# Masked graph attention with residual layer norm: another cut of the segments, column values spread by products, and a tail in halves

### What does this kernel compute?

```python
def reference(x, adj, entity_embs, W, a):       # x 8192x64, adj 8192x8192 int32, entity_embs 8192x64
    Wh, We = x @ W, entity_embs @ W             # W 64x64
    scores = (Wh @ a[:64, 0])[:, None] + (We @ a[64:, 0])[None, :]     # s_n + t_m
    e = where(scores > 0, scores, 0.2 * scores)
    e = where(adj > 0, e, -9e15)
    h = softmax(e, axis=1) @ entity_embs + x
    return layernorm(x + elu(h))                # over the 64 features, eps 1e-5
```

### What was edited?

- Segments of 2, 6, 10, 21 and 26 tiles; 25 tiles in place of 34 get their guard by a product; the adjacency arrives in pieces cut at the segments' ends and at a list of cuts, and the first segment is one piece.
- t is found in two parts (39 and 26 tiles) in place of three (20, 20, 25). The second part is worked out at tile 26.
- s, least t, a and beta are spread over the partitions by products whose stationary operand is a column, broadcast, and whose moving operand is the identity. The diagonal matrices that VectorE made for this are gone (`spread_diag`, `a_rep`).
- Every segment's beta now goes through PSUM and a ScalarE copy into `beta_row`, and the products that add it have one row (K = 1).
- Sums are turned with `is_transpose`; eviction of acc and of the denominators are two steps.
- The end: h, exp, y and the statistics in two halves; the inverse root by Ln and Exp on ScalarE with a Newton step on VectorE in place of GpSimd's power.

```diff
-SEGMENTS = [5, 5, 10, 20, 25]
-ON_ACT = [1, 1, 1, 0.75, 0.4]
-LEADS = [2, 2, 3, 5]
-ROW_TILES = [5, 5, 10, 8, 6]
-T_TILES = [0, 20, 40]
+SEGMENTS = [2, 6, 10, 21, 26]
+ON_ACT = [0.7, 1, 1, 0.8, 0.5]
+LEADS = [1, 4, 2, 5]
+ROW_TILES = [2, 4, 10, 6, 3]
+T_TILES = [0, 39]
+T_AT = [0, 26]
-ENT_AFTER_PIECE = [0, 0, 4]
+CUTS = [2, 4, 10, 19, 26, 33, 38]
+ENT_AFTER_PIECE = [0, 1]
-RELU_AHEAD = 3
-BETA_AT = 3
-ENT_SUM_AT = 48
+RELU_AHEAD = 2
+BETA_AT = 2
+ENT_SUM_AT = 51
...
-        USES = [(S8, 0), (LARGEST, 0)]
-        BETA_USES = {max(FIRST[s] - LEADS[s - 1] + BETA_AT, FIRST[s - 1]): s for s in WITH_ROW}
+        USES = [(S8, 0), (LARGEST, 0), (BETA, 0)]
+        BETA_USES = {min(FIRST[s] - LEADS[s - 1] + BETA_AT, FIRST[s] - 1): s for s in range(1, S)}
...
             sp.dma_start(w_in, W).then_inc(small_in[0], 16)
-            for c in range(2):
-                sp.dma_start(a_in[:, c:c + 1], a[c * F:(c + 1) * F, :]).then_inc(small_in[1 + c], 16)
...
-            pool.wait_ge(guard_step, GUARD_STEPS * S)
+            pool.wait_ge(beta_made, S)
             sum_tiles()
-            pool.wait_ge(var_made, 1)
-            nc.gpsimd.tensor_tensor(stat[:, 1, :], stat[:, 0, :], minus_half[:], ALU.pow).then_inc(rstd_made, 1)
...
             def keep_beta_row(s, slot):
-                act.wait_ge(beta_spread, WITH_ROW.index(s) + 1)
-                nc.scalar.activation(beta_row[P // 2:P, :], z[P // 2:P, slot, 0], ACT.Copy).then_inc(beta_row_made, 1)
+                act.wait_ge(beta_spread, s + 1)
...
+                nc.scalar.activation(beta_row[P // 2:P, s % 2], z[P // 2:P, slot, 0], ACT.Copy).then_inc(beta_row_made, 1)
...
+            act.wait_ge(var_made, 1)
+            nc.scalar.activation(stat[:, 1, :], stat[:, 0, :], ACT.Ln).then_inc(log_made, 1)
+            act.wait_ge(log_made, 1)
+            nc.scalar.activation(stat[:, 1, :], stat[:, 1, :], ACT.Exp, scale=-0.5).then_inc(rstd_made, 1)
...
             pe.wait_ge(s_made, 1)
-            for half in range(HALVES):
-                mm = pe.matmul(z[:, 0, half], ones[:], s8_diag[:, half_cols(half)], start=True, stop=True)
+            for b in range(RB):
+                mm = pe.matmul(scores(0)[:, b * P:(b + 1) * P], s8_col[:, b:b + 1].broadcast_to([P, P]), ident[:],
+                               start=(b % CB == 0), stop=(b % CB == CB - 1), is_transpose=True)
...
             def spread_beta(s, slot):
                 pe.wait_ge(beta_made, s + 1)
-                for half in range(HALVES):
-                    at = 2 * P // 4 + half * P // 4
-                    mm = pe.matmul(z[at:at + P // 4, slot, 0], ones_bf[:, 0:P // 4], beta_diag[:, s % 2, half_cols(half)],
-                                   start=True, stop=True)
+                for b in range(RB):
+                    at = (2 + b // CB) * P // 4
+                    mm = pe.matmul(z[at:at + P // 4, slot, 0, b % CB * P:(b % CB + 1) * P],
+                                   beta[:, s, b:b + 1].broadcast_to([P, P // 4]), ident_bf[:],
+                                   start=(b % CB == 0), stop=(b % CB == CB - 1))
...
                 if by_row:
                     for half in range(HALVES):
-                        mm = pe.matmul(z[:, slot, half], ones_bf[:], beta_diag[:, s % 2, half_cols(half)],
+                        at = (2 + half) * P // 4
+                        mm = pe.matmul(z[:, slot, half], ones_bf[at:at + 1, :], beta_row[at:at + 1, s % 2, :],
                                        start=False, stop=True, skip_group_check=True)
...
                 for c in range(CB):
                     mm = pe.matmul(z[:, slot, 0, c * P:(c + 1) * P], acc_sb[:, c * P:(c + 1) * P], ident[:],
-                                   start=(c == 0), stop=(c == CB - 1))
+                                   start=(c == 0), stop=(c == CB - 1), is_transpose=True)
...
-                spread_diag(beta_diag[:, s % 2], ident_bf, beta[:, s, :]).then_inc(beta_made, 1)
...
-                    if next_part is not None and i == SEGMENTS[s] - CHUNK:
+                    if next_part is not None and k == T_AT[next_part]:
                         steps_to_guard.append((find_t, (next_part,)))
...
-            then(nc.vector.tensor_tensor(h.rearrange(blocks_of, h=HALVES), ... ALU.mult))
-            nc.vector.tensor_tensor(h, h, num, ALU.add).then_inc(h_made, 1)
+            for b in range(RB):
+                at = b % CB * P + b // CB * F
+                ins = nc.vector.scalar_tensor_tensor(out=h[:, b, :], in0=z[:, last, 0, at:at + F], scalar=scale[:, S - 1, b:b + 1],
+                                                     in1=num[:, b, :], op0=ALU.mult, op1=ALU.add)
+                if b % CB == CB - 1:
+                    ins.then_inc(h_made, 1)
...
-            then(nc.vector.tensor_tensor(y, y, mean_var[:, :, 0:1].broadcast_to([P, RB, F]), ALU.subtract))
-            nc.vector.tensor_tensor(res, y, stretch(rstd), ALU.mult).then_inc(res_made, 1)
+            then(nc.vector.scalar_tensor_tensor(out=stat[:, 2, :], in0=rstd, scalar=-0.5, in1=rstd, op0=ALU.mult, op1=ALU.mult))
+            then(nc.vector.tensor_tensor(stat[:, 2, :], stat[:, 2, :], var, ALU.mult))
+            then(nc.vector.scalar_tensor_tensor(out=rstd, in0=stat[:, 2, :], scalar=1.5, in1=rstd, op0=ALU.add, op1=ALU.mult))
+            for b in range(RB):
+                ins = nc.vector.tensor_scalar(res[:, b, :], y[:, b, :], mean_var[:, b, 0:1], stat[:, 1, b:b + 1],
+                                              ALU.subtract, ALU.mult)
```

More of the change, by code:

```diff
@@ L63, in build_program @@
     FIRST = [sum(SEGMENTS[:s]) for s in range(S + 1)]
-    assert FIRST[S] == KT and all(f % CHUNK == 0 for f in FIRST)
+    assert FIRST[S] == KT and min(SEGMENTS[2:]) > 2
     T_PARTS = T_TILES + [KT]
@@ L73, in build_program @@
                 for q in range(PARTS)]
-    T_STEPS = [sum(2 * len(T_BLOCKS[r]) + 2 for r in range(q)) for q in range(PARTS + 1)]
+    T_STEPS = [sum(2 * len(T_BLOCKS[r]) + 1 for r in range(q)) for q in range(PARTS + 1)]
     assert S <= FIRST[2]
@@ L90, in build_program @@
         pairs += -(-SEGMENTS[s] // 2)
[L91 to L96, removed]
+    cuts = sorted(set(range(0, KT + 1, CHUNK)) | set(FIRST) | set(CUTS))
+    PIECES = list(zip(cuts, cuts[1:]))
     PIECE_OF = [next(q for q, (at, end) in enumerate(PIECES) if at <= k < end) for k in range(KT)]
@@ L426, in keep_sums @@
                                      ).then_inc(sums_kept, 1)
+            for c in range(2):
+                act.dma_start(a_in[:, c:c + 1], a[c * F:(c + 1) * F, :]).then_inc(small_in[1 + c], 16)
+            nc.scalar.preload_act_table_set("natural_log_exp_and_others")
             act.wait_ge(dve_consts, 1)
@@ L433, in _ @@
             act.wait_ge(s8_kept, 1)
-            for u in range(2, RELU_AHEAD):
-                relu(u)
+            for u in range(RELU_AHEAD):
+                if USES[u][0] == TILE and BY_ACT[USES[u][1]]:
+                    relu(u)
             for u, (kind, q) in enumerate(USES[:-1]):
+                evicts = kind == TILE and SEG[q] > 0 and q == FIRST[SEG[q]] + EVICT_AT
                 if kind == TILE:
@@ L447, in _ @@
                         relu(u + RELU_AHEAD)
-                if kind == TILE and SEG[q] > 0 and q == FIRST[SEG[q]] + EVICT_AT:
-                    evict(SEG[q] - 1)
+                if evicts:
+                    evict_den(SEG[q] - 1)
                 if kind == TILE and q == FIRST[S - 1] + JOIN_AT - 2:
@@ L453, in _ @@
                     nc.scalar.activation(scale[:], scale[:], ACT.Exp).then_inc(scale_made, 1)
-            evict(S - 1)
-            act.wait_ge(h_made, 1)
-            nc.scalar.activation(e_h, h, ACT.Exp).then_inc(elu_made, 1)
+            evict_den(S - 1)
+            for part in range(2):
+                act.wait_ge(h_made, part + 1)
+                nc.scalar.activation(e_h[:, in_part(part)], h[:, in_part(part)], ACT.Exp).then_inc(elu_made, 1)
+            act.wait_ge(var_made, 1)
+            nc.scalar.activation(stat[:, 1, :], stat[:, 0, :], ACT.Ln).then_inc(log_made, 1)
+            act.wait_ge(log_made, 1)
+            nc.scalar.activation(stat[:, 1, :], stat[:, 1, :], ACT.Exp, scale=-0.5).then_inc(rstd_made, 1)
         @block.tensor
@@ L592, in _ @@
                     if q + 1 == KT:
+                        for k in range(KT - LAG, KT - 1):
+                            if ENDS_PAIR[k]:
+                                pe.wait_ge(probs_made, k + 1)
+                                add_up(k)
+                        pe.wait_ge(probs_made, KT)
+                        add_up(KT - 1)
                         for k in range(KT - LAG, KT):
-                            if ENDS_PAIR[k] and k + 1 == KT:
-                                pe.wait_ge(probs_made, KT)
-                                add_up(k)
                             weigh(k)
-                            if ENDS_PAIR[k] and k + 1 < KT:
-                                add_up(k)
                 elif kind != S8:
@@ L716, in find_largest @@
```

(28 more changed lines are left out.)

110 lines of the change are left out of this document (45 added, 65 removed).

### Where does the old version spend its time?

How to read it: one execution, slowest core, us unless ns; L and a number is a source line. 1 busy time by engine, 2 the same in 40 slices (tenths; PEclk the granted TensorE clock), 3 DMA queues, 4 the chain that set the end, 5 groups by cost and what they waited for, 6 DMA issues and landing times.

```text
span 214.5 us, 2983 instructions; the slowest of 8 cores (210.5 to 214.5 us)
## 1 busy us (share of the span) xinstructions
PE 172.9 (81%) x862; PEld 49.9 (23%) x862; DVE 142.5 (66%) x273; ACT 131.3 (61%) x134; POOL 24.8 (12%) x39
## 2 busy tenths in 40 slices
PE   0416169699798997699999999999999999999600
PEld 0202022112431331212242212122422221121300
DVE  3388783899698799796745895539265865333582
ACT  2000639868298767168888897896675769674110
POOL 4960000000000000000000000588000000000003
PEclk9999859979999999579999999999999999999975
DMA  2999999999999999999992000000000000000001
GB/s 36 182 158 199 207 169 193 216 188 162 171 172 159 183 184 159 179 164 174 175 166 51 5 2 0 0 10 2 0 3 0 0 0 0 3 3 0 0 0 49
DMA packets 3800, 19.96 MB, mean 93 GB/s; under 512 B 650, under 2 KB 712, under 8 KB 2760
## 3 DMA queue, kind: packets, MB, share of 16 engines
q0 software_dynamic: 2736, 17.04, 47.5%
q1 hardware_dynamic: 1048, 2.74, 4.9%
HBM read 36.49 MB, written 0.26 MB: 171 GB/s over the span
## 4 chain that ended last, share of the span: by engine, by line
PE 62%; DVE 17%; issue 8%; DMA 8%; POOLq 1%; another core or an unknown queue 1%; DVEq 1%; POOL 1%
PE acc L546 25%; PE z L527 14%; PE acc_den L560 13%; DMA mask<-adj 7%; PE z L532 5%; DVE largest L721 3%; DVE mask L705 3%; DVE t_max L738 2%; PE z L500 2%; PE z L568 2%; DVE largest L725 1%; DVE beta_diag L263 1%; POOLq L109 1%; DVE t_raw L648 1%
## 5 line engine op out<-in xcount | busy, mean ns | idle before, releaser
L546 PE MATMUL acc<-probs,ent_sb 128*64 128x512 f32 x260 | 69.5, 627 | 1.1 <-ACT acc_sb L417 1.0
L392 ACT ACTIVATE z<-s_row,t 128x1024 f32<-128x1024 f32 x45 | 50.1, 1114 | 15.6 <-DVE t_max L738 12.8
L399 ACT ACTIVATE probs<-z,t 128x1024 f32<-128x1024 f32 x45 | 49.5, 1106 | 15.7 <-PE z L532 11.8
L769 DVE SCALAR_TENSOR_TENSOR probs<-s_row,t_neg,z 128x1024 f32<-128x1024 f32 x20 | 25.6, 1280 | 33.0 <-PE z L527 19.5
L527 PE MATMUL z<-mask,score_weights 128*128 128x512 bf16 x130 | 39.4, 397 | 6.0 <-DVE beta_diag L263 5.9
L560 PE MATMUL acc_den<-probs,ones 128*1 128x512 f32 x260 | 35.7, 598 | 0.0
L402 ACT ACTIVATE probs<-probs,t_col 128x1024 f32<-128x1024 f32 x20 | 22.9, 1144 | 13.7 <-DVE probs L769 13.7
L705 DVE TENSOR_SCALAR mask<-mask,w_col 128x1024 bf16<-128x1024 bf16 x65 | 28.3, 481 | 3.2 <-DMA mask<-adj 2.9
L721 DVE TENSOR_TENSOR largest<-largest,mask 128x2048 bf16<-128x2048 bf16 (+1 forms) x24 | 27.7, 1153 | 0.6 <-DVE mask L705 0.3
L546 PEld LDWEIGHTS acc<-probs,ent_sb 128*64 128x64 f32 x260 | 14.2, 137 | 33.2 <-issue 33.2
L532 PE MATMUL z<-beta_diag,ones_bf 128*128 128x512 bf16 x68 | 21.7, 402 | 0.0
(11 more groups left out here) (106 smaller groups left out, 108.9 us busy)
## 6 DMA issues: line engine op xcount, KB each, us to landing
mask<-adj POOLq DMA_DIRECT2D x8, 1280.0 KB, 68.4
mask<-adj POOLq DMA_DIRECT2D x6, 512.0 KB, 32.3
mask<-adj POOLq DMA_DIRECT2D x4, 768.0 KB, 51.5
ent_sb<-ent SPq DMA_DIRECT2D x2, 640.0 KB, 9.7
ent_sb<-ent SPq DMA_DIRECT2D x1, 800.0 KB, 12.6
x_sb<-x SPq DMA_DIRECT2D x1, 256.0 KB, 7.3
mask<-adj POOLq DMA_DIRECT2D x1, 256.0 KB, 15.2
out<-probs SPq DMA_DIRECT2D x1, 256.0 KB, 2.0
```

The lines of the kernel that those rows point to most:

```text
L392: nc.scalar.activation(scores(u % Z_SLOTS), s8_row[:], ACT.Relu, bias=t_8[:, k:k + 1]).then_inc(relu_made, 1)
L399: ins = nc.scalar.activation(probs[:, SLOT[k]], scores(slot), ACT.Exp, bias=t_2[:, k:k + 1])
L546: mm = pe.matmul(acc[half * F:(half + 1) * F, :], ent_sb[:, k, :], probs[:, SLOT[k], half_cols(half)], start=(k == FIRST[s]), stop=(k == F ...
L769: nc.vector.scalar_tensor_tensor(out=probs[:, SLOT[k]], in0=s8_row[:], scalar=t_neg8[:, k:k + 1], in1=scores(Z_OF[k]), op0=ALU.max, op1=AL ...
```

### What were the times without the change?

| what | us |
|---|---|
| median of 3 runs (lowest, highest) | 215.14 (215.02, 216.08) |
| profiled execution: time, span of its slowest core (core 7) | 216.01, 214.5 |
| span of the other cores | 210.5 to 213.5 |
| busy in the span: PE, DVE, ACT | 172.9, 142.5, 131.3 |
| first score of tile 0 (L527) starts at | 28.92 |
| last `acc` product (L546) starts at | 198.90 |
| t of part 0 (20 tiles): first product starts, least t reduced | 10.04, 13.74 |
| the power on GpSimd (L378), one operation near the end | 1.98 |
| DVE L916 ends, L918 starts (what the power is waited for) | 209.74, 211.37 |

### What was expected?

VectorE was taken to bound the path up to the fourth guard, TensorE behind it. Terms -4 + 1.9 - 2.9 - 2.7 - 0.8 = -8.5 us, with about 1 us given back, made 207.6 us; range 203.5 to 212.5 us.

### Did it help?

The kernel now needs 3.1% less time.

The changed kernel takes 208.79 us (median of 4 runs, 208.31 to 209.62) against 215.56 us (215.02 to 216.08) for the kernel before, run on the same chip. The ratio is 0.969, with a 95% interval of 0.965 to 0.973: 3.1% faster. In the profiled execution (208.82 us) the slowest core is core 0, with a span of 207.3 us; the others have 204.4 to 207.2 us.

The account below looks back on a forecast made before the run.

Parts of the forecast that it names:

- The step on TensorE's work behind the fold: Behind the fourth fold, TensorE: one more tile queued +1.9 us, fewer guard products -2.9 us, sums turned in one pass -2.7 us.
- The third turn: Last of three turns of the sums, each in one pass instead of two, forecast to save about 0.9 us each.
- the saving on guard products: Behind the fourth fold: guard products for 11 tiles against 17, about 0.48 us a tile, -2.9 us.
- the waits that come back: Relus only two ahead and the guard's new way over TensorE and ScalarE give about 1 us back.
- The step on the fourth fold: Up to the fourth guard: VectorE's saved and moved work brings the fold 4 us earlier; the adjacency's arrival begins to bind.
- The step on the start: Before the first score: t of 39 tiles needs twice the 3.3 us on VectorE; first score at 31 to 32 us.
- The step on the tail: At the kernel's end: halves, and Ln, Exp and Newton for the power of 1.98 us, gain about 0.8 us.
- The strongest way to the other side: Entities of 39 tiles share DMA with first adjacency, land some 8 us later, guards move, relus stall: 217 us; slower: 0.06.

Follow-up runs that it names:

- the old cut alone: Changed kernel with only the old cut of the segments put back (5, 5, 10, 20, 25 tiles, with its pieces, parts of t and first leads): 212.35 us, ratio 0.985.

### Why was the prediction right, and where its steps missed?

The forecast was 207.6 us, 203.5 to 212.5, faster with a chance of 0.88; measured were 208.79 us, 3.1% less than before (ratio 0.969, 0.965 to 0.973). The direction and the size hold, the size in part by luck. Several of the steps behind them do not.

**The main cause.** Behind the fourth guard TensorE is the limit, and the change takes work from it. It was measured from both sides. The kernel before with only this cut (guard products for 6 and 3 tiles in place of 8 and 6 in the last two segments, sums turned in one pass) had a ratio of 0.981 (0.976 to 0.985), 1.9% faster. The changed kernel with this work put back had 0.988 (0.985 to 0.992), 2.0% over the changed kernel. From fourth fold to last product, on cores at a granted clock of 1.00, the cut took the kernel before from 110.3 to 106.2 us, and putting the work back took the changed kernel from 109.45 to 112.95 us. In the profiled executions (medians over the cores) it is the same amount on both sides:

| kernel | first score to last product, us |
|---|---|
| before | 170.2 |
| before, with this work of TensorE cut | 166.5 |
| changed, with this work put back | 165.3 |
| changed | 161.6 |

So this work is 3.7 of 8.6 us there, and by the ratios somewhat more than half of the 3.1%. The other 4.9 us are the rest of the change, and they are not divided among its parts. Shorter work of VectorE in a guard belongs to it: with a diagonal of 1.22 us put back in each guard the changed kernel was 2.0% slower (ratio 0.989, 0.984 to 0.993), though a part of that went with a lower granted clock. The new schedule belongs to it too: with all the new operations on the old schedule (and its 8 and 6 tiles of guard products) the ratio was only 0.992 (0.989 to 0.994), and first score to last product took 170.1 us.

**TensorE's clock, which the forecast had left out, gave a part.** From 28 to 80 us the granted clock was 0.93 to 0.97 on all cores of the kernel before and 1.00 on seven of the eight of the changed one. Behind the fold, six cores of the kernel before were at 0.97 to 0.98 and took 111.9 to 112.9 us to the last product, where the two at 1.00 took 110.3 us; seven cores of the changed kernel took 109.45 us at 1.00. The same 573 products kept TensorE busy for 111.76 us at 0.97 and for 109.20 us at 1.00. So behind the fold 1.9 us of what the median core gained goes with the clock (112.2 - 110.3). What it gave ahead of the fold was not separated, and why it was higher was not tested.

**The step on TensorE's work behind the fold (one tile more +1.9, guard products -2.9, turns of the sums -2.7 us, together -3.7 us) was right in mechanism, and it was luck that the time came out too.** The third turn, -0.9 us of it, lies behind the last product, so the step says -2.8 us from fold to last product. The median cores have just that, 112.2 and 109.4 us, but 1.9 us of it are clock. At equal clock TensorE was busy for 2.8 us less (109.20 and 106.36 us) and idle for 2.0 us more, and the stretch was 0.85 us shorter (110.30 and 109.45 us). The new idle time is waits for relus (1.2 us) and for beta's row (1.1 us) behind the fold (core 1). The third turn brought little: from the last product's end to the first step of h it was 3.84 us before (203.75 - 199.91) and 3.67 us in the changed kernel (196.28 - 192.61), where VectorE's steps set the pace.

Inside the sum the saving on guard products was sized too small: the forecast took 0.48 us for the guard product of a tile, in both kernels. These are TensorE's timelines around one tile with such a product, of the kernel before (core 7) and of the changed one (core 0), both at a granted clock of 2.4 GHz:

```profile
37.46 0.59 PE L527 MATMUL z<-mask,score_weights 128*128 128x512 bf16 x2
...
37.90 0.59 PE L532 MATMUL z<-beta_diag,ones_bf 128*128 128x512 bf16 x2
...
38.42 1.08 PE L546 MATMUL acc<-probs,ent_sb 128*64 128x512 f32 x4
```

```profile
80.80 0.59 PE L539 MATMUL z<-mask,score_weights 128*128 128x512 bf16 x2
...
81.32 0.09 PEld L545 LDWEIGHTS z<-beta_row,ones_bf 1*128 1x128 bf16 x2 [0.42 <-issue]
81.32 0.39 PE L545 MATMUL z<-beta_row,ones_bf 1*128 1x512 bf16 x2
...
81.64 1.08 PE L559 MATMUL acc<-probs,ent_sb 128*64 128x512 f32 x4
```

Score and guard product together took 0.96 us (38.42 - 37.46) and take 0.84 us (81.64 - 80.80). A tile without one takes 0.485 us for its score (0.97 for two), so the product cost 0.47 us before and costs 0.35 us with one row. Behind the fold stand 16 and 10 such tiles (32 and 20 products in the traces; the forecast counted 17 and 11, with the same difference): 7.5 against 3.5 us, so -4.0 us, not -2.9. About 1 us of that is not found again in TensorE's busy time, and where it went stays open. The two one-row products take 0.39 us together, where the two of before take 0.59 us: they run side by side, and their weight loads end within 0.09 us. They lie in two row groups (partitions 64 and 96). The Trainium skill says in "TensorE: Matmul & The Clock Gate", Part 3, "The mechanism", that a weight load for a row group that does not conflict is pulled ahead of products in flight; both loads in 0.09 us, beside a product of 0.39 us, agree with it. No run here separates the number of rows from the row group.

The forecast had put the waits that come back at about 1 us in all. They are larger: between 30 and 200 us TensorE waits 2.8 us for relus and 2.0 us for beta's row on most cores of the changed kernel, where the kernel before has no waits of these two kinds (it waited 2.0 us there for a guard's diagonal).

**The step on the fourth fold (4 us earlier, with the adjacency's arrival beginning to bind) was too small, and wrong on what binds.** The median fold came 5.3 us earlier (85.9 to 80.6), on the slowest cores 7.5 us. The forecast let VectorE's shorter work bring it. That alone did not: with the new operations on the old schedule the fold came at 86.6 us. Nor did less work of TensorE alone: with only that cut in the kernel before, turns ahead of the fold among it, the fold came at 86.5 us. In the changed kernel it is not the adjacency that sets the fold: with t worked out eight tiles later VectorE waited 3.4 us more for the DMA on core 0, the fold came 0.9 us later after the first score (52.9 against 51.9 us), and the kernel kept its time (0.970, 0.968 to 0.972). The fold is set by TensorE's queue, in which the least t and the turn of the largest codes stand behind tile 16. Core 1 of the changed kernel, VectorE and then TensorE:

```profile
80.23 0.29 DVE L667 TENSOR_REDUCE t_min<-z 128x1 f32<-128x128 f32 x1 [2.00 <-PE z L488]
```

```profile
79.80 0.32 PE L488 MATMUL z<-ident,part_min 128*128 128x128 f32 x1
81.26 0.61 PE L511 MATMUL z<-ident_bf,largest 128*128 128x128 bf16 x8 [1.14 <-DVE largest L734]
...
85.90 0.59 PE L539 MATMUL z<-mask,score_weights 128*128 128x512 bf16 x2 [1.07 <-ACT beta_row L399]
```

VectorE waits for L488 on all eight cores (1.4 to 3.5 us), has nothing left to do but take the least t and the fold, and TensorE then waits for it and for beta's row. With this place one tile earlier in the queue the fold came 1.8 us earlier after the first score (50.1 against 51.9 us), and the kernel was no faster (0.972, 0.967 to 0.976): when the fold comes is no longer worth anything by itself, since TensorE has the same work to do around it. In the same way one tile of TensorE's work (1.9 us) that now lies behind the fold and no longer in front of it is no gain.

**What the schedule is for.** The forecast put the new way of beta, over TensorE and ScalarE, and relus only two ahead at a cost of about 1 us together. On another schedule the way of beta costs more. ScalarE works its queue in order, and the copy of beta stands in it behind exponentials and relus. With relus three ahead in place of two TensorE waited 4.6 us for these copies (core 1), not 2.0, and the kernel was at 0.978 (0.971 to 0.986); with the new operations on the old schedule a single copy of beta kept TensorE waiting for 2.81 us. Which of the other numbers of the schedule (cut, shares of ScalarE, leads, parts of t) is worth how much stays open; the old cut alone gave 0.985, with an interval (0.979 to 0.992) too wide to divide it.

**The step on the start (first score at 31 to 32 us in place of 28.92) missed.** Measured were 28.47 us on the slowest core and 28.5 on the median core (28.3 before). The entities of 39 tiles were used from 11.02 us, 1.0 us later than before (10.04 us), and t took 3.05 us more (from 11.02 to 17.77 us, against 10.04 to 13.74), near the 3.3 us of the forecast. What gave these back is work of VectorE that is gone ahead of the first fold: codes for two tiles in place of five, no maxima but the fold, and no diagonal of s. The forecast had not counted these for the start. The missing diagonal of beta gave nothing here: from first fold to first score the median core took 5.9 us, against 5.5 before.

**The step on the tail (-0.8 us) missed.** From the end of the last product to the issue of the store it was 12.2 us before (212.14 - 199.91) and is 12.3 us now (204.94 - 192.61). The end of the kernel before, and of the changed one:

```profile
209.29 1.98 POOL L378 TENSOR_TENSOR stat<-stat,minus_half 128x8 f32<-128x8 f32 x1 [59.59 <-DVE stat L915]
211.37 0.69 DVE L918 TENSOR_TENSOR probs<-probs,stat 128x512 f32<-128x512 f32 x1 [1.64 <-POOL stat L378]
```

```profile
202.18 0.17 DVE L927 SCALAR_TENSOR_TENSOR stat<-stat 128x8 f32<-128x8 f32 x1 [0.70 <-ACT stat L463]
...
203.00 1.87 DVE L931 TENSOR_SCALAR probs<-probs,stat 128x64 f32<-128x64 f32 x8
```

The root itself got quicker: from the start of the variance's last step to the last scaling 2.40 us before (211.37 - 208.97) and 1.70 us now (203.00 - 201.30). But the last scaling, which now takes the mean off as well, is eight operations of 64 elements, 1.87 us, in place of one of 512, 0.69 us; the subtraction of before (L916, 0.68 us) was hidden behind the power. "VectorE: DVE Perf Modes" of the Trainium skill, in its section on the TRN2 errata, says that a VectorE operation that reads SBUF pays a fixed latency, once for a large tile and again for each of many small ones. These two rows, though of two kinds of operation, agree with it (0.69 us for 512 elements, 1.87 us for the same 512 in eight).

**The strongest way to the other side (entities landing 8 us late, every guard moving with them, 217 us) did not come.** A part of it is real: a late start is carried to the end. On core 2 of the changed kernel the first t product began at 13.79 us and the first score at 31.25 us; on core 1 at 10.70 and 28.15 us. From first score to last product the two took 161.3 and 161.7 us, so core 2 ended 2.6 us later.

### What carries over to other kernels?

Find the stage in which one engine is busy without a gap, and count what a change takes from that engine there: that term paid the same in the old and in the new kernel, 3.7 us from first score to last product. Compare elapsed times of such a stretch only between cores with the same granted clock: here 1.9 of 2.8 us were clock. Work taken from VectorE brought nothing between first score and last product as long as the schedule stayed the old one: look for the small operation (here one copy of 0.59 us) that stands behind large ones in a third engine's queue. Splitting one operation into eight, here so that each takes its own mean and root, cost 1.18 us (1.87 against 0.69), more than the 0.70 us that the quicker root gave.

### What did the runs show of the hardware that was not expected?

- The granted clock of TensorE differed from core to core in one execution of the same program. From 78 to 90 us of the kernel before it was 1.00 on cores 2 and 6 and 0.76 to 0.94 on the others. The two took 110.3 us from fourth fold to last product, the others 111.9 to 112.9. In the changed kernel it was 1.00 in that stretch on all eight cores. Behind the fold only core 0 of it lost clock: TensorE waited 1.97 us for a relu, and the granted clock was 0.72 in the stretch from 98 to 104 us. That core took 113.1 us from fold to last product, the other seven 109.45 us each.
- Turning a 128x512 f32 tile by products with the identity is eight instructions without `is_transpose` and four with it. From the start of the first turn of a segment to the start of the next score it was 1.88 us in the kernel before (155.42 - 153.54, core 7) and 0.93 us in the changed one (147.85 - 146.92, core 0). The forecast had this saving right, at 0.9 us.
